# GpSimd's order of splits, and the place of the second expert's weight loads, in a fused decoder layer

### What does this kernel compute?

```python
x = layernorm(x + self_attn(x))          # softmax(theta(q k^T)) v
qh, kh, vh = proj(x, W_q), proj(ctx, W_k), proj(ctx, W_v)     # 16 heads of 16
attn = softmax(qh @ kh.T / 4 + mask)     # needs the maximum of each row
x = layernorm(x + (attn @ vh) @ W_o.T + b_o)
scores = softmax(x @ gate_w.T).T         # 16 experts x 2048 tokens
weight, idx = top_k(scores, 256)
g, u = x[idx] @ Wg.T, x[idx] @ Wu.T      # each expert: 1024 hidden
eo = (gelu(g) * u) @ Wd.T * weight
out = scatter_add(eo) + (gelu(x @ Sg.T) * (x @ Su.T)) @ Sd.T   # shared expert
x = layernorm(x + out)
```

### Which lines change?

GpSimd splits the first maxima before half 1 of query block 2 and no longer after it. SyncE issues the second expert's three weight loads after two of the four stores of sums and no longer after all four; ScalarE waits for the twelve sums before it starts the experts, and VectorE splits the first expert's gathered rows after all of its weights and no longer after five of twelve pieces.

```diff
@@ attend, on_gpsimd
-            for n, half in ((1, 0), (1, 1), (2, 0), (2, 1)):
+            for n, half in ((1, 0), (1, 1), (2, 0)):
                 split_queries(n, half)
             split_maxima(0)
+            split_queries(2, 1)
             split_queries(3, 0)
             split_queries(3, 1)
@@ route_and_experts, on_sync
-            for n in range(NB):
-                sp.wait_ge(acc_ready, QT * min(n + 1, NB - 1))
+            for n in range(NB - 2):
+                sp.wait_ge(acc_ready, QT * (n + 1))
                 sp.dma_start(rows(s.acc)[:, QT * n:QT * (n + 1), :], s.act[:, QT * n:QT * (n + 1), :]).then_inc(acc_out, 16)
-            with sp.Fori(1, E) as e:
+            for n, name in enumerate(WEIGHTS):
+                sp.wait_ge(w_low, W_PIECES * (n + 1))
+                load_weight(sp, s, name, 1)
+            sp.wait_ge(acc_ready, QT * (NB - 1))
+            for n in range(NB - 2, NB):
+                sp.dma_start(rows(s.acc)[:, QT * n:QT * (n + 1), :], s.act[:, QT * n:QT * (n + 1), :]).then_inc(acc_out, 16)
+            with sp.Fori(2, E) as e:
@@ route_and_experts, on_scalar
+            act.wait_ge(acc_ready, NT - QT)
             with act.Fori(0, E // 2 - 1) as pair:
@@ route_and_experts, on_vector
             for n in range(W_ALL):
                 split_pieces(0, 0, n, n + 1, split)
-                if n == W_PIECES:
-                    split_rows(0, 0)
+            split_rows(0, 0)
```

### What did one profiled run look like?

One profiled execution on the slowest core, in us unless ns is written; L12 is line 12 of the kernel. 1 busy time (PEld: TensorE's weight loads), 2 busy tenths in 40 slices (PEclk: granted clock), 3 DMA queues, 4 the chain that ended last, 5 costly groups with the idle time before them and its releaser, 6 DMA issues.

```text
span 1304.0 us, 25925 instructions
## 1 busy us (share of the span) xinstructions
PE 1252.0 (96%) x9934; PEld 838.1 (64%) x9934; DVE 1033.2 (79%) x1697; ACT 873.6 (67%) x1673; POOL 280.2 (21%) x432
## 2 busy tenths in 40 slices
PE   7999999998999999999999999998998999999996
PEld 4889889962444444444444444444457999999995
DVE  4678777877899999999999999535666888888884
ACT  3566766722788888888888888763334666667753
POOL 0035444523000200000000000013342333333333
PEclk9999999998899999999999999999998999999998
DMA  5930020064043400000000000104005666666643
GB/s 198 269 45 1 2 58 1 2 74 99 33 56 50 50 2 2 2 2 2 2 2 2 2 2 2 50 17 150 17 14 186 221 196 219 224 204 190 214 116 103
DMA packets 40338, 100.46 MB, mean 77 GB/s; under 512 B 7608, under 2 KB 23540, under 8 KB 33972
## 3 DMA queue, kind: packets, MB, share of 16 engines
q1 hardware_dynamic: 33868, 88.10, 22.5%
q0 software_dynamic: 5856, 8.39, 3.5%
q10 hardware_dynamic: 520, 2.67, 1.7%
HBM read 81.03 MB, written 17.86 MB: 76 GB/s over the span
## 4 chain that ended last, share of the span: by engine, by line
PE 88%; DVE 5%; ACT 3%; POOL 1%; DMA 1%; issue 1%; SPq 0%; ACTq 0%; POOLq 0%; DVEq 0%
PE o_ps L1271 18%; PE gu_ps L89 14%; PE e_ps L1286 11%; PE a_ps L1200 10%; PE d_ps L89 7%; PE scores L89 7%; PE y L89 6%; PE gu_ps L1886 3%; PE turned L672 2%; DVE chunk_max L1382 2%; PE pj L89 1%; ACT xprobs L1370 1%; PE pj L257 1%; PE a_ps L1232 1%; PE a_ps L1221 1%
## 5 line engine op out<-in xcount | busy, mean ns | idle before, releaser
L1370 ACT ACTIVATE xprobs<-e_ps 128x512 f32<-128x512 f32 (+1 forms) x832 | 451.3, 596 | 96.5 <-PE e_ps L1286 91.3
L1382 DVE TENSOR_REDUCE chunk_max<-a_ps 128x2 f32<-128x800 f32 (+1 forms) x512 | 479.7, 988 | 45.6 <-PE a_ps L1200 38.8
L1271 PE MATMUL o_ps<-xprobs,cv 128*32 128x256 f32 (+1 forms) x3328 | 267.8, 394 | 4.8 <-ACT xout_sb L1358 4.3
L1200 PE MATMUL a_ps<-k_stack,q_stack 50*128 50x400 f32 (+1 forms) x768 | 157.5, 397 | 0.0
L1286 PE MATMUL e_ps<-q_stack,k_stack 52*128 52x512 f32 (+1 forms) x624 | 144.3, 444 | 0.0
L1271 PEld LDWEIGHTS o_ps<-xprobs,cv 128*32 128x32 f32 (+1 forms) x3328 | 65.8, 108 | 121.9 <-issue 66.2
L1200 PEld LDWEIGHTS a_ps<-k_stack,q_stack 50*128 50x128 f32 x768 | 73.2, 183 | 80.3 <-issue 34.2
L89 PE MATMUL gu_ps<-xgT,w_parts_gate 128*128 128x256 f32 x768 | 114.7, 286 | 4.4 <-DVE e_product L2177 3.4
L89 PE MATMUL gu_ps<-xgT,w_parts_up 128*128 128x256 f32 x768 | 114.2, 285 | 0.0
L1142 POOL CAST max_part<-neg_max 128x16 fp32r<-128x16 f32 x16 | 3.1, 196 | 483.9 <-DVE neg_max L1396 483.9
L2083 ACT ACTIVATE e_gelu<-gu_ps 128x256 f32<-128x256 f32 x128 | 49.1, 383 | 86.0 <-PE gu_ps L89 86.0
(11 more groups left out here) (283 smaller groups left out, 1832.7 us busy)
## 6 DMA issues: line engine op xcount, KB each, us to landing
w_raw_gate<-in_wg SPq DMA_DIRECT2D x16, 1024.0 KB, 5.2
w_raw_up<-in_wu SPq DMA_DIRECT2D x16, 1024.0 KB, 4.8
w_raw_down<-in_wd SPq DMA_DIRECT2D x16, 1024.0 KB, 4.9
q_stack<-q_parts SPq DMA_DIRECT2D x18, 256.0 KB
k_parts<-cv SPq DMA_DIRECT2D x2, 1602.0 KB
q_parts<-q_part SPq DMA_DIRECT2D x6, 512.0 KB, 3.2
k_stack<-k_parts SPq DMA_DIRECT2D x6, 400.5 KB
k_stack<-k_parts ACTq DMA_DIRECT2D x6, 400.5 KB
```

The source lines that it names most:

```text
L1200: mm = pe.matmul(a_ps[place["chunk", c] % 2][:, BLK * ab:BLK * ab + b - a], queries(s, n, p)[rows, qt * P:(qt + 1) * P], s.k_stack[p // 4] ...
L1271: mm = pe.matmul(o_ps[VW * h:VW * (h + 1), at], s.cv[0:rows, j, G * g + h, :], probs[0:rows, (it * STEPS + j) % 2, h, at], start=(j == 0 a ...
L1370: act.activation(probs[0:rows, (it * STEPS + j) % 2, h, :], e_ps[at % 3][0:rows, :], ACT.Exp).then_inc(exp_done, 1)
L1382: dve.tensor_reduce(chunk_max[:, it % 2, 2 * pair:2 * pair + 2, qt, quarter], a_ps[at % 2][:, :].rearrange("p (a n) -> p a n", a=2)[:, :, ...
```

### How long did it take before?

| what | value |
|---|---|
| median of three runs | 1311.96 us (1310.64 to 1312.84) |
| the profiled execution, its own time | 1306.22 us |
| its span | 1304.0 us |
| TensorE matmuls busy | 1252.0 us (96%) |
| VectorE busy | 1033.2 us (79%) |
| ScalarE busy | 873.6 us (67%) |
| GpSimd busy | 280.2 us (21%) |
| mean granted clock of TensorE | 0.987 |
| SyncE's wait for the sums before a store (L1773) | 84.6 us, 3 waits |

### Did it help?

New time over old: 0.9889, so faster.

| what | before | after |
|---|---|---|
| median of four executions | 1312.40 us | 1297.28 us (1295.56 to 1299.00) |
| ratio, 95% interval | | 0.9889 [0.9875, 0.9903] |
| the profiled execution, its own time | 1306.22 us | 1295.56 us |
| its span | 1304.0 us | 1293.5 us |
| TensorE matmuls busy | 1252.0 us | 1249.4 us |

The kernel is faster by 15.1 us, or 1.1%.

What follows compares the result with a forecast made beforehand. The prediction took TensorE as the engine all others follow at both seams, so its idle time is paid in full. It summed 1312.0 - 4.5 - 6 = 1301.5 us, range 1298.5 to 1307.

Steps and rivals of the forecast that it cites:

- I count 4.5 us: Head of cross-attention: 3.23 us wait goes, up to 3.1 us of low clock returns, maxima's memory way and reductions give part back.
- I count 6 us: Entry to the experts: 3.4 us stop and 2.4 us of low clock go, first expert starts some 0.4 us sooner.
- 0.4 us for an earlier start of the first expert: Second seam: VectorE's splits no longer sit behind the gathered rows, so TensorE starts the first expert some 0.4 us sooner.
- the terms: The two gains subtracted from 1312.0 us: 4.5 us at the first seam and 6 us at the second.
- The start of the sum: The 1312.0 us for the kernel before, from which the forecast subtracted 4.5 and 6 us.
- The strongest way to the other side: Entry to experts: VectorE's seven splits delay GpSimd's gather and last sums some 5 us, eating both gains and 2 more: 1314 us.

### Why was the prediction wrong, and where it was right?

**Measured outcome and its main cause.** The kernel went from 1312.4 to 1297.3 us. The cause is that two idle stretches of TensorE, the engine that all others follow, are gone together with the stretches at half clock (spells) behind them. At the first seam, the head of cross-attention, TensorE waited 3.2 us because the small split of the first row maxima sat behind a larger split in GpSimd's queue. With GpSimd's order changed alone the kernel was 6.6 us faster by its medians (5.6 by the ratio). At the second seam, the entry to the experts, TensorE stopped for 3.4 us because the second expert's gate weights were loaded late, behind two stores. With the loads moved alone it was 5.6 us faster. The whole, measured a second time, gave 12.0 us. At each seam all four traces in which TensorE waited have a spell of 3 to 7 us behind the wait, and none of the four in which it did not wait has one there.

**Direction and mechanism: right.** The forecast named both waits and the low clock behind each, and expected the new waits to bind nobody. The trace after shows no idle time before the turning of the maxima, clock 1.00 behind both seams, and the gate load issued at 976.65 us, 8.3 us ahead of its first use. One premise holds at the second seam only, that TensorE is busy throughout behind both: behind the first it was busy for 6.3 of 7.2 us and kept the full clock there, but a spell of 6.8 us came at the start of the main loop, where the kernel before has one too.

**The step that failed: the size of the first seam, "I count 4.5 us".** The forecast added the wait (3.2 us) and the low clock (up to 3.1 us) and took 1.8 us off again, because the maxima's way through memory and VectorE's reductions were thought to give a part back. They gave back 0.2 us at most. From the turned maxima to the main loop the kernel after took 7.3 us, and a kernel with the wait filled by idle products 7.2 us, against 10.2 us in the trace the forecast used; so 2.9 of the 3.1 us came back. The store of query block 2 did still go out first, as the forecast said: in the kernel after the store of the maxima starts 3.8 us after they were turned, and in the kernel with the filled wait 0.6 us after. But the way took the same time in both, so nobody waited for that store. From the first maxima to the main loop the traces went from 15.5 us to 9.2 us, 6.3 us in place of the 4.5 counted. Against three more traces with the old order and the wait, of 14.1, 14.1 and 15.4 us, it is 4.9, 4.9 and 6.3 us: the size depends on how long the spell is. Its low end is 0.4 us above the 4.5, and the mean of the four, 14.8 us, puts it at 5.6 us, 1.1 us above. Timed alone, this half gave 6.6 us (ratio interval 0.9936 to 0.9978, so 3 to 8 us).

**The second seam, "I count 6 us": nearly right in size.** Alone it gave 5.4 us, and 5.2 us by the stretch from the token lists to the last down load (270.4 us as the mean of four traces without the change, 265.1 to 265.3 in four with it). The trace that the forecast read had the longest of these stretches, 271.3 us. It put the low clock at 2.4 us; 5.2 us at half clock are 2.6. Its 0.4 us for an earlier start of the first expert by VectorE's order can't be found: TensorE sat idle for 1.0 us before that expert in the kernel before and after alike, and with the loads moved alone the kernel was as fast (1305.3 us) as with VectorE's order too (1305.4 us).

**What of the miss is not in the terms.** The forecast was 1301.5 us, with a range down to 1298.5, and 1297.3 was measured. By the medians of the second measurement the terms were 12.0 - 10.5 = 1.5 us short. The ratio and the traces put the whole gain lower, at 11.3 and at 5.6 + 5.2 = 10.8 us, so it may be as little as 0.3 us. The start of the sum, 1312.0 us from three executions, was 1.1 us above the 1310.9 us that 26 executions of the kernel before gave. The last 1.6 us are the difference between the two measurements of the kernel after, 1297.3 us over four executions and 1298.9 us over six, the second within the range. This difference goes with the granted clock: its mean was 0.988 over the four and 0.986 over the six, and executions of equal clock agree within 1.5 us. So more than half of the miss, 2.7 of 4.2 us, is scatter from execution to execution, and the four executions of the kernel after had a good draw of spells; for the first three of the kernel before the clock isn't known. What decides the draw stays open.

**The strongest way to the other side: its start is there, its price is small.** VectorE's splits did run beside GpSimd's gather. The second and third of GpSimd's four gather issues took 1.21 us each, where before they took 0.95 and 0.96. The second one, in the kernel before and after:

```profile
973.70 0.95 POOL L1797 DMA_INDIRECT xg<-x_rows,load_numbers  x1 [0.30 <-issue]
...
969.37 1.21 POOL L1804 DMA_INDIRECT xg<-x_rows,load_numbers  x1 [0.30 <-issue]
```

From the copy of the first numbers to the end of the last issue it was 8.0 us in place of 7.3: 0.7 us and not 5. VectorE's order is the cause of the longer issues: all three traces with its new order show 1.21 us, and all five without it, the one with the loads moved alone among them, show 0.95 and 0.96. TensorE didn't wait for it, since its own products of the shared expert ran until 981.9 us. The Trainium skill's page "SBUF — State Buffer" (section "SBUF: two separate sides") says that a VectorE instruction with two inputs in SBUF and a GpSimd instruction that reads SBUF take turns on a shared pair of ports, each for the whole instruction. These rows fit that, but no run isolates the ports as the reason.

### What carries over to other kernels?

A short wait of TensorE at the seam of two stages costs more than its idle time: here 3.2 us idle cost 4.9 to 6.3 us, and the windows behind the wait show the rest as a low granted clock. Look for the cause in the order of one queue: a small job behind a large one that nobody waits for, or a load behind a store whose data come late. One trace is one draw of the spells at half clock, so take the difference of two kernels stretch by stretch between the same instructions, and leave out the stretches that the change can't touch. Where the granted clock of every execution is recorded, put executions of equal clock side by side: at 0.984, twelve of the kernel before took 1310.1 us on average and two of the kernel after 1301.9, so about 8 us of the gain are there at the same clock. The rest is that the kernel after gets a higher one.

### What did the runs show of the hardware that was not expected?

The same kernel does not get the same clock. A wait of 2.95 us in the router stage, the same in all eight traces, was followed by 6 us or more at 0.50 in four of them, by 3.4 us in one and by none in three. At the start of cross-attention's main loop every one of the eight traces had a spell, of about 7 to 17 us, though TensorE had no idle stretch over 1 us just before it; it was busy for 50 to 86% of the 3 us before each. The 26 executions of the kernel before spread over 7.5 us, nearly two thirds of the 12 us that this change is worth, and the spread follows the clock: about 0.8 us for each 0.001 of its mean.
